# First layer of a two-layer adaLN transformer: experts in two halves of columns, a shorter choice of tokens, row-scaled merged tokens and five unread products

## The chip, the cores and the metric

One Trainium2 chip, 8 cores on two dies of four. Each core runs the same program for itself; no core waits for another. The time is that of the slowest core, in microseconds of the device. All data are fp32 in this part of the kernel.

## What is computed

Two layers over `x` of 2 x 2048 x 128. Each layer is an attention and a mixture of experts, with layer norms modulated by six vectors of 128 (`sa, ca, ga, sb, cb, gb`) between them. The change lies in the first layer's experts, which choose tokens (each of 32 experts takes, of the 2048 tokens of a batch entry, the 8 with the largest share; the kernel handles them as four groups of 512):

```python
h = _layernorm(x) * (1 + cb) + sb
logits = einsum('bsd,ed->bse', h, gate_w) + gate_b
probs = softmax(logits, axis=-2)                 # over the tokens
vals, idx = top_k(probs over the tokens, 8)      # per expert
merged = sum of the chosen tokens of h, each times its probability
hid = gelu([merged, 1] @ w1)                     # per expert, 128 -> 512
o = [hid, 1] @ w2                                # per expert, 512 -> 128
out[token] += o * probability                    # back to the chosen tokens
x = x + gb * out
```

The second layer (attention with normalised queries and keys, 8 experts of which each token takes 2) follows and is not touched.

## The kernel before

The program is written out by hand for five engines, with a semaphore for each hand-over; on each engine the order of the lines is the order of the work. Tensors of the first layer: `X` (tokens), `VX` (normalised tokens and a column of ones), `LOGIT`, `REST` and `EXPL` (three parts of `Z`, each 128 rows of expert and group by 512 tokens), `SC` (the shares of the chosen tokens, zero elsewhere), `ST` (`SC` turned), `W1` and `W2` (all experts' weights, resident), `VQ` (a zeroed tensor in which every 32nd column holds a value, so that a window of 32 columns is a stationary operand with one expert's vector in one column).

The first layer ends as follows, each step waiting for the one before. TensorE makes the logits of 32 experts in four groups of rows (`LOGIT`). VectorE takes the 8 largest of each row (`GTOP`), gathers the four groups' candidates on 32 rows (`CAND`), takes their 8 largest (`TOP`), marks the kept ones in five operations (`LEFT`, `CAND`, `KEPT`), copies them back to the four groups (`KEPTG`, four copies that also carry minus the maximum in column `K0`), and marks the chosen tokens among the 512 logits of each row by a replacement and a comparison (`REST`). ScalarE makes the exponential and its sum (`EXPL`, `ESUM`), TensorE adds the sums of the four groups (`FOURS`), VectorE takes the reciprocal (`RSUM`) and the product `SC`. TensorE turns `SC`, ScalarE copies it out (`ST`), and TensorE sums the merged tokens and, with the ones, the sum of shares, in four column groups. VectorE copies both (`MG`, `MGSUM`), TensorE turns both while it adds the four column groups (`QUARTERS`), and VectorE applies the modulation columns and writes `MGT` into every 32nd column of `VQ`.

The first expert product (line 1677) runs over 8 rounds of 4 experts, side by side in four column groups of the array, 512 columns each, into one PSUM bank. ScalarE copies it to `HROW`, TensorE turns it in four transposes (L1685), VectorE adds the bias (`HPRE`), ScalarE applies Gelu into the stepped columns of `VQ` (`HE`). The second product (L1695) runs over 32 experts by 4 parts of 128, again in four column groups, after waits for the four loads of `W2`. `OROW`, `REORDER` and `OE` bring the result back to the rows of `SC`, L1708 spreads it to the tokens, and the second layer begins (L1177).

Beside this thread TensorE turns three of the second layer's modulation rows (L1451) after the first product, POOL computes the signs and sizes of that layer's gates (`gates`) and small constants after `MGT`, and SyncE issues the loads of `W2` as their place comes free (the last one when the logits are done), then the second layer's weights after `OE`. `modulation(MOD1, 1)` on ScalarE copies the second layer's modulation out of PSUM after the logits. An fp32 product shows as two records of TensorE, a transpose as one.

## Time and profile before

| | us |
|---|---|
| Median of 3 runs | 309.29 (309.09 to 319.42) |
| The profiled execution | 310.42 |
| Its slowest core's span (core 5) | 308.7 |
| Spans of the eight cores | 302.8 to 308.7 |
| TensorE busy on core 5 | 238.3 (77%) |
| VectorE busy | 206.0 (67%) |
| ScalarE busy | 152.7 (49%) |
| POOL busy | 88.7 (29%) |

The profiled execution's time contains the span of its slowest core and some 1.7 us around it. A share of busy time is a mean over stages that differ; the part that the change touches lies between 98 and 132 us of the span. In the rows further down, times are us from the start of the span, PE is TensorE, PEld its weight loads, DVE VectorE, ACT ScalarE, POOL GpSimd and SPq the queue of SyncE. PEclk is the granted clock as a share of 2.4 GHz, 0.50 being 1.2 GHz.

### The profile page before, as it was taken

Reading aid. Unit: us, or ns where it says so; the run is one execution under the profiler, and the core shown is the slowest. Engines: PE = TensorE matmul, PEld = TensorE weight load, DVE = VectorE, ACT = ScalarE, POOL = GpSimd, SP = SyncE. Lnnn points to the kernel's source line nnn. Section 1 sums busy time; section 2 is a strip of 40 time slices with the busy share of each in tenths; the row PEclk is TensorE's granted clock in tenths of the full one; section 3 lists DMA queues with packets and bytes.
Section 4 is the critical chain, followed back from the end, with each engine's and each line's share of the span. In section 5 each row is a group of like instructions: output and inputs, shape, how many; then the busy total and the mean of one; then the engine's idle time right before and its main releaser. Section 6 shows DMA issues by size and latency. Waiting matters only on the chain.

```text
span 308.7 us, 4850 instructions; the slowest of 8 cores (302.8 to 308.7 us)
## 1 busy us (share of the span) xinstructions
PE 238.3 (77%) x1664; PEld 155.7 (50%) x1664; DVE 206.0 (67%) x641; ACT 152.7 (49%) x280; POOL 88.7 (29%) x103
## 2 busy tenths in 40 slices
PE   0539799999993388934866699786789999999983
PEld 0217556554440233834756533232457888777761
DVE  0899976488454530079794857879567777877773
ACT  2438166434544202003658779888525456545450
POOL 6259242634411050014320006767530000500000
PEclk9999699999998559975557758999977999999996
DMA  6999910006019940061000003445300430000001
GB/s 135 274 339 338 323 42 2 2 0 255 18 34 307 306 172 2 4 146 75 1 0 0 3 0 104 105 139 169 104 0 1 138 138 2 0 0 2 0 0 34
DMA packets 9287, 28.66 MB, mean 93 GB/s; under 512 B 1128, under 2 KB 3624, under 8 KB 8240
## 3 DMA queue, kind: packets, MB, share of 16 engines
q1 hardware_dynamic: 9264, 28.36, 29.2%
q8 instruction: 13, 0.21, 0.3%
q14 instruction: 10, 0.08, 0.1%
HBM read 28.08 MB, written 0.28 MB: 92 GB/s over the span
## 4 chain that ended last, share of the span: by engine, by line
PE 44%; DVE 32%; ACT 10%; issue 5%; DMA 4%; POOL 3%; DVEq 0%; SPq 0%; ACTq 0%
PE pair L1865 7%; PE pair L1556 5%; PE pair L1567 4%; DVE STATS L938 4%; PE pair L1876 4%; DVE PROB L1386 4%; PE pair L1677 3%; DVE PROB L1283 3%; ACT HPART L898 3%; DVE HPART L1380 2%; PE pair L1695 2%; PE pair L1796 2%; DVE MV L947 2%; ACT PROB L873 2%; DMA WMOD<-in_wmod 2%
## 5 line engine op out<-in xcount | busy, mean ns | idle before, releaser
L1865 PE MATMUL pair<-FTPART,WPART 128*128 128x512 f32 x192 | 50.9, 404 | 0.4 <-DVE RL L1337 0.4
L659 POOL TENSOR_TENSOR WPART<-WG,WPART 128x512 fp32r<-128x512 f32 x24 | 31.1, 1322 | 68.7 <-ACT WPART L909 36.4
L574 POOL TENSOR_TENSOR RSTD<-VAR,HALF 128x4 f32<-128x4 f32 x25 | 26.4, 1056 | 69.8 <-DVE VAR L952 69.7
L1865 PEld LDWEIGHTS pair<-FTPART,WPART 128*128 128x128 f32 x192 | 37.6, 196 | 8.7 <-issue 0.4
L898 ACT ACTIVATE HPART<-PROB 128x512 fp32r<-128x512 f32 x32 | 20.3, 634 | 32.8 <-DVE PROB L1386 32.8
L873 ACT ACTIVATE PROB<-pair 128x1024 f32<-128x1024 f32 x34 | 32.4, 1028 | 5.7 <-PE pair L1796 4.0
L1380 DVE TENSOR_TENSOR HPART<-PROB,HPART 128x512 fp32r<-128x512 f32 x32 | 23.3, 729 | 16.3 <-ACT HPART L898 15.4
L1876 PE MATMUL pair<-HPART,WPART 128*128 128x512 f32 x96 | 28.6, 407 | 3.7 <-DVE HPART L1380 3.7
L1283 DVE TENSOR_TENSOR PROB<-PROB,MASK 128x128 f32<-128x128 f32 (+1 forms) x34 | 22.1, 671 | 6.2 <-ACT PROB L873 6.2
L1796 PE MATMUL pair<-PROB,VQ 128*32 128x512 f32 (+15 forms) x256 | 19.7, 421 | 6.7 <-DVE PROB L1283 6.4
L1386 DVE TENSOR_TENSOR PROB<-pair,PROB 128x512 f32<-128x512 f32 x32 | 21.9, 684 | 2.6 <-PE pair L1865 2.5
L1876 PEld LDWEIGHTS pair<-HPART,WPART 128*128 128x128 f32 x96 | 17.7, 192 | 9.9 <-DVE HPART L1380 6.7
L903 ACT ACTIVATE PROB<-pair 128x512 f32<-128x512 f32 x32 | 18.7, 585 | 1.1 <-PE pair L1865 1.1
L682 ACT ACTIVATE ZA<-H,SHIFT,RSTD 128x128 f32<-128x128 f32 x16 | 6.6, 480 | 19.2 <-POOL SHIFT L582 19.2
L1556 PE MATMUL pair<-LATE,SECOND 128*128 128x512 f32 x32 | 15.4, 612 | 0.0
L1731 PE MATMUL pair<-WQKV,FT 128*128 128x128 f32 x32 | 11.1, 448 | 5.3 <-ACT FT L820 3.3
L1796 PEld LDWEIGHTS pair<-PROB,VQ 128*32 128x32 f32 x256 | 6.6, 111 | 17.0 <-DVE PROB L1283 11.0
L1567 PE MATMUL pair<-LATE,SECOND 128*128 128x512 f32 x32 | 14.4, 592 | 0.0
L739 ACT ACTIVATE LATE<-pair,FIRST 128x512 f32<-128x512 f32 x16 | 11.0, 687 | 5.9 <-PE pair L1556 5.7
L1781 PE MATMUL pair<-SCRATCH,KPAIR 64*128 64x512 bf16 (+15 forms) x128 | 12.8, 307 | 0.9 <-ACT PROB L873 0.9
L1456 PE MATMUL pair<-IDENT,Z 128*128 128x128 f32 x32 | 6.1, 325 | 8.4 <-ACT Z L682 6.2
L1717 PE MATMUL pair<-IDENT,ZA 128*128 128x128 f32 x16 | 4.4, 430 | 9.9 <-ACT ZA L682 9.9
(249 smaller groups left out, 452.4 us busy)
## 6 DMA issues: line engine op xcount, KB each, us to landing
W<-in_w SPq DMA_DIRECT2D x4, 2048.0 KB, 22.0
LATE<-in_w SPq DMA_DIRECT2D x4, 2048.0 KB, 12.3
WG<-in_wg SPq DMA_DIRECT2D x8, 256.0 KB, 2.8
WG<-in_wu SPq DMA_DIRECT2D x8, 256.0 KB, 3.3
WG<-in_wd SPq DMA_DIRECT2D x8, 256.0 KB, 3.8
VQ<-shares SPq DMA_DIRECT2D x8, 256.0 KB, 3.3
X<-in_x SPq DMA_DIRECT2D x4, 256.0 KB, 8.1
WMOD<-in_wmod SPq DMA_DIRECT2D x2, 384.0 KB, 18.1
```

The source lines that it names most:

```text
L574: rstd = pool.tensor_tensor(RSTD[:, g, :], VAR[:, g, :], HALF[:, :], ALU.pow)
L659: i = pool.tensor_tensor(WPART[1][:, m % RING, k, :], WG[:, m % 2, k, :], WPART[0][:, m % RING, k, :], ALU.subtract)
L873: act.activation(PROB[:, u % 4], PAIRS[u % 3][:, :, :], ACT.Exp, scale=SIM_SCALE).then_inc(s_p, 1)
L898: act.activation(HPART[0][:, k % HALVED, :], HS[:, k % HIDDEN, :], ACT.Copy).then_inc(s_hhi, 1)
L1283: dve.tensor_tensor(first, first, mask, ALU.mult).then_inc(s_pm, 1)
L1380: dve.tensor_tensor(HPART[1][:, k % HALVED, :], HS[:, k % HIDDEN, :], HPART[0][:, k % HALVED, :], ALU.subtract).then_inc(s_hlo, 1)
L1386: dve.tensor_tensor(HS[:, n % HIDDEN, :], up_bank(n), SILU[:, n % 2, :], ALU.mult).then_inc(s_hs, 1)
L1556: pe.matmul(BANK[2 + c % 2], F1W[:, P * c:P * (c + 1)], XNT[:, GW * g:GW * (g + 1)], start=True, stop=True).then_inc(s_f1, 1)
L1567: i = pe.matmul(ffn_bank(g), F2W[:, c, :], GH[:, g % 2, c, :], start=(c == 0), stop=(c == FC - 1))
L1796: i = pe.matmul(BANK[6 + q][32 * h:32 * (h + 1), GW - w:GW], VQ[:, kt, QH * q + h, :], PROB[:, u % 4, bank, at:at + w], start=(kt == 0), s ...
L1865: i = pe.matmul(bank, WPART[w][:, m % RING, k, P * c:P * (c + 1)], FTPART[f][:, :], start=(step == 0), stop=(step == 2))
L1876: i = pe.matmul(out_bank(m), WPART[w][:, m % RING, 2, P * c:P * (c + 1)], HPART[f][:, n % HALVED, :], start=(c + step == 0), stop=(c == FC ...
```

## The change

- **Experts in halves.** The first product is made for columns 0 to 255 of all experts into one bank, then for 256 to 511 into another. The turn of the first half's hidden rows stands inside the second half, after its third round; the turn of the second half's stands inside the second product. The second product runs over parts 0 and 1 of all experts, then over parts 2 and 3. Bias, Gelu and the copy to `HROW` are made by halves too. `MGT` gets a zeroed place of its own in `Z` (`MERGED`), since `VQ` is written while it is still read.
- **Choice.** Candidates are replaced by the highest number instead of the lowest, and one operation makes `KEPT` where four stood. Minus the maximum is copied to the groups by ScalarE. The comparison on `REST` becomes part of the operation that makes `SC`, and `SC` is no longer divided by the sum: POOL makes the identity times `RSUM` (`INVERSE`), TensorE multiplies by it where it turned `SC` before (true products in place of transposes), and `OE` is scaled by `RSUM`.
- **Merged tokens.** The modulation is applied by rows before the turn (a product with `MOD`'s row, a one-column copy `MGROW`, a scaled sum), one TensorE product turns the result, and a copy writes `MGT`.
- **Unread products.** Four products of `IDENT` with 512 columns of `X` after the logits, a fifth after the sum's product. Nothing reads them.
- POOL's `gates(MOD1, 1)` and the constants follow `INVERSE` and the zeroing of `MERGED`, no longer `MGT`.

```diff
@@ -298,12 +298,13 @@
         SIGNS = GH[:, 0].rearrange("p c n -> p (c n)")[:, 0:4 * P].rearrange("p (b d) -> p b d", b=4), Z[:, TILES - 4:TILES, :]
         STEPPED = VQ[:, :, :, ROUNDS - 1].rearrange("p t h -> p (t h)")
         WINDOWS = VQ[:, :, :, :].rearrange("p t h r -> p (t h r)")
-        MGT = STEPPED[:, 0:E0]
+        MERGED = Z[:, :, :].rearrange("p t d -> p (t d)")[:, 0:32 * (E0 + 1)]
+        MGT = MERGED.rearrange("p (n r) -> p n r", r=32)[:, 0:E0, ROUNDS - 1]
         HE = STEPPED.rearrange("p (i j c) -> p c j i", i=ROUNDS, j=COLG)
 
-        def window(n, i):
-
-            return WINDOWS[:, 32 * n + ROUNDS - 1 - i:32 * (n + 1) + ROUNDS - 1 - i]
+        def window(of, n, i):
+
+            return of[:, 32 * n + ROUNDS - 1 - i:32 * (n + 1) + ROUNDS - 1 - i]
 
         HROW = KTOK[:, :, :, :].rearrange("p g t f -> p (g t f)")[:, 0:FF]
         W2 = LATE[:, :].rearrange("p (e c o) -> p e c o", e=E0, c=FC)
@@ -481,6 +482,9 @@
 
             return slice(GT * g, GT * (g + 1))
 
+        def half_of(half, n):
+            return slice(n // 2 * half, n // 2 * (half + 1))
+
         def across(row, n=GT):
             return row.unsqueeze(1).to_broadcast([P, n, P])
 
@@ -638,7 +642,10 @@
             rsqrt("c", 3)
 
 
-            pool.wait_ge(s_mgt, 1)
+            pool.wait_ge(s_softmax, 2)
+            pool.tensor_scalar(INVERSE[:, :], IDENT[:, :], RSUM[:, :], None, ALU.mult).then_inc(s_softmax, 1)
+            pool.wait_ge(s_sc, 1)
+            pool.memset(MERGED, 0.0).then_inc(s_zero, 1)
             gates(MOD1, 1)
             for e in range(E1):
                 pool.memset(EIGHT[:, e:e + 1], float(e)).then_inc(s_const, 1)
@@ -790,17 +797,23 @@
 
             act.preload_act_table(ACT.Exp)
             modulation(MOD1, 1)
-            act.wait_ge(s_top, 8 + GROUPS)
+            act.wait_ge(s_top, 4)
+            for g in range(GROUPS):
+                i = act.activation(KEPTG[E0 * g:E0 * (g + 1), K0:K0 + 1], KEPT[:, g, K0:K0 + 1], ACT.Copy)
+            i.then_inc(s_softmax, 1)
+            act.wait_ge(s_softmax, 1)
             act.wait_ge(s_logit, 1)
             act.activation(EXPL, LOGIT, ACT.Exp, bias=KEPTG[:, K0:K0 + 1], accum_out=ESUM[:, :]).then_inc(s_expl, 1)
             act.wait_ge(s_str, 1)
             act.activation(ST[:, :, :].rearrange("p k e -> p (k e)"), BANK[1], ACT.Copy).then_inc(s_st, 1)
             act.preload_act_table(ACT.Gelu)
             act.wait_ge(s_mgt, 1)
-            act.wait_ge(s_eh, 1)
-            act.activation(HROW, BANK[2], ACT.Copy).then_inc(s_hrow, 1)
-            act.wait_ge(s_hpre, 1)
-            act.activation(HE, HPRE[:, :].rearrange("p (c j i) -> p c j i", c=FC, j=COLG), ACT.Gelu).then_inc(s_he, 1)
+            for half in range(HALVES):
+                act.wait_ge(s_eh, half + 1)
+                act.activation(HROW[:, half_of(half, FF)], BANK[2 + half][:, 0:FF // 2], ACT.Copy).then_inc(s_hrow, 1)
+                act.wait_ge(s_hpre, half + 1)
+                act.activation(HE[:, half_of(half, FC)], HPRE[:, :].rearrange("p (c j i) -> p c j i", c=FC, j=COLG)[:, half_of(half, FC)],
+                               ACT.Gelu).then_inc(s_he, 1)
 
             act.preload_act_table(ACT.Sqrt)
 
@@ -1118,58 +1131,58 @@
             dve.max(TOP[:, :], CAND[:, :]).then_inc(s_top, 1)
             dve.wait_ge(s_top, 3)
             dve.tensor_scalar(KEPT[:, :, K0], TOP[:, 0:1].to_broadcast([E0, GROUPS]), -1.0, None, ALU.mult)
-            dve.match_replace(LEFT[:, :], TOP[:, :], CAND[:, :], LOWEST).then_inc(s_top, 1)
+            dve.match_replace(LEFT[:, :], TOP[:, :], CAND[:, :], HIGHEST).then_inc(s_top, 1)
+
             dve.wait_ge(s_top, 4)
-            dve.tensor_tensor(LEFT[:, :], LEFT[:, :], CAND[:, :], ALU.not_equal).then_inc(s_top, 1)
+            dve.scalar_tensor_tensor(out=KEPT[:, :, 0:K0], in0=LEFT[:, :].rearrange("p (g k) -> p g k", g=GROUPS), scalar=-HIGHEST,
+                                     in1=CAND[:, :].rearrange("p (g k) -> p g k", g=GROUPS), op0=ALU.add, op1=ALU.add).then_inc(s_top, 1)
             dve.wait_ge(s_top, 5)
-
-            dve.tensor_tensor(CAND[:, :], CAND[:, :], LEFT[:, :], ALU.mult).then_inc(s_top, 1)
-            dve.wait_ge(s_top, 6)
-            dve.tensor_scalar(LEFT[:, :], LEFT[:, :], -HIGHEST, HIGHEST, ALU.mult, ALU.add).then_inc(s_top, 1)
-            dve.wait_ge(s_top, 7)
-            dve.tensor_tensor(KEPT[:, :, 0:K0], CAND[:, :].rearrange("p (g k) -> p g k", g=GROUPS),
-                              LEFT[:, :].rearrange("p (g k) -> p g k", g=GROUPS), ALU.add).then_inc(s_top, 1)
-            dve.wait_ge(s_top, 8)
             for g in range(GROUPS):
-                dve.tensor_copy(KEPTG[E0 * g:E0 * (g + 1), :], KEPT[:, g, :]).then_inc(s_top, 1)
-            dve.wait_ge(s_top, 8 + GROUPS)
+                dve.tensor_copy(KEPTG[E0 * g:E0 * (g + 1), 0:K0], KEPT[:, g, 0:K0]).then_inc(s_top, 1)
+            dve.wait_ge(s_top, 5 + GROUPS)
             dve.match_replace(REST, KEPTG[:, 0:K0], LOGIT, LOWEST).then_inc(s_top, 1)
-            dve.wait_ge(s_top, 9 + GROUPS)
-            dve.tensor_tensor(REST, REST, LOGIT, ALU.not_equal).then_inc(s_top, 1)
             dve.wait_ge(s_esum, 1)
-            dve.reciprocal(RSUM[:, :], BANK[2][:, 0:1]).then_inc(s_top, 1)
-            dve.wait_ge(s_top, 11 + GROUPS)
-            dve.scalar_tensor_tensor(out=SC, in0=EXPL, scalar=RSUM[:, :], in1=REST, op0=ALU.mult, op1=ALU.mult)\
+            dve.reciprocal(RSUM[:, :], BANK[2][:, 0:1]).then_inc(s_softmax, 1)
+            dve.wait_ge(s_top, 6 + GROUPS)
+            dve.scalar_tensor_tensor(out=SC, in0=REST, scalar=LOWEST, in1=EXPL, op0=ALU.is_equal, op1=ALU.mult)\
                 .then_inc(s_sc, 1)
 
             dve.wait_ge(s_mg, 1)
-            dve.tensor_copy(MG[:, :], BANK[3][:, 0:P])
-            dve.tensor_copy(MGSUM[:, :], BANK[3][:, P:P + 1].to_broadcast([P, P])).then_inc(s_mgc, 1)
+            dve.tensor_tensor(MG[:, :], BANK[3][:, 0:P], MOD[:, CB, :], ALU.mult)
+            dve.tensor_copy(MGROW[:, :], BANK[3][:, P:P + 1]).then_inc(s_mgc, 1)
+            dve.wait_ge(s_mgc, 1)
+            dve.scalar_tensor_tensor(out=MG[:, :], in0=MOD[:, SB, :], scalar=MGROW[:, :], in1=MG[:, :], op0=ALU.mult,
+                                     op1=ALU.add).then_inc(s_mgc, 1)
             dve.wait_ge(s_mgtr, 1)
-            dve.tensor_scalar(SHIFTED[:, :], BANK[4][:, E0:2 * E0], MODC0[:, 2:3], None, ALU.mult).then_inc(s_mgc, 1)
-            dve.wait_ge(s_mgc, 2)
-            dve.wait_ge(s_zero, 4)
-            dve.scalar_tensor_tensor(out=MGT, in0=BANK[4][:, 0:E0], scalar=MODC0[:, 1:2], in1=SHIFTED[:, :], op0=ALU.mult,
-                                     op1=ALU.add).then_inc(s_mgt, 1)
+            dve.wait_ge(s_zero, 5)
+            dve.tensor_copy(MGT, BANK[4][:, 0:E0]).then_inc(s_mgt, 1)
 
             masks()
             dve.wait_ge(s_second, 16)
             reordered = IDENT[:, :].rearrange("p (j r) -> p r j", j=COLG)[:, 0:ROUNDS, :]
             for g in range(GROUPS):
                 i = dve.tensor_copy(REORDER[:, g, :].rearrange("p (i j) -> p i j", j=COLG), reordered)
-            i.then_inc(s_reorder, 1)
+            i.then_inc(s_orow, 1)
+
+            def hidden_biased(half):
+
+                dve.wait_ge(s_ehtr, half + 1)
+                turned = BANK[6 + half][:, 0:FF // 2].rearrange("p (c j r) -> p c j r", j=COLG, r=P // COLG)[:, :, :, 0:ROUNDS]
+                dve.tensor_tensor(HPRE[:, :].rearrange("p (c j i) -> p c j i", c=FC, j=COLG)[:, half_of(half, FC)], turned,
+                                  B1T[:, :].rearrange("p (i j c) -> p c j i", j=COLG, c=FC)[:, half_of(half, FC)], ALU.add)\
+                    .then_inc(s_hpre, 1)
+
+            hidden_biased(0)
             dve.wait_ge(s_modt, 2)
             dve.tensor_copy(MODC[:, :], BANK[5].rearrange("p (k d) -> p k d", d=P)[:, 0:3, 0]).then_inc(s_modc, 1)
-
-            dve.wait_ge(s_ehtr, 1)
-            turned = BANK[6].rearrange("p (c j r) -> p c j r", c=FC, j=COLG)[:, :, :, 0:ROUNDS]
-            dve.tensor_tensor(HPRE[:, :].rearrange("p (c j i) -> p c j i", c=FC, j=COLG), turned,
-                              B1T[:, :].rearrange("p (i j c) -> p c j i", j=COLG, c=FC), ALU.add).then_inc(s_hpre, 1)
+            hidden_biased(1)
             dve.wait_ge(s_eo, 1)
             dve.tensor_tensor(OROW[:, :], BANK[0][:, 0:P], B2R[:, :], ALU.add).then_inc(s_orow, 1)
             dve.wait_ge(s_otr, 1)
             dve.wait_ge(s_mod, 4)
-            dve.tensor_tensor(OE[:, :], BANK[2][:, 0:P], MOD[:, GB, :], ALU.mult).then_inc(s_oe, 1)
+
+            dve.scalar_tensor_tensor(out=OE[:, :], in0=BANK[2][:, 0:P], scalar=RSUM[:, :], in1=MOD[:, GB, :], op0=ALU.mult, op1=ALU.mult)\
+                .then_inc(s_oe, 1)
             hd_at = lambda g: lambda t: H[:, GT * g + t, :]
 
             def spread_added(g):
@@ -1652,11 +1665,20 @@
                               skip_group_check=True)
             i.then_inc(s_lg, 1)
 
+            def unread(products):
+
+                for _ in range(products):
+                    pe.matmul(BANK[5], IDENT[:, :], X[:, 0:GT, :].rearrange("p t d -> p (t d)"), start=True, stop=True)
+
+            pe.wait_ge(s_x3, GROUPS)
+            unread(4)
             pe.wait_ge(s_expl, 1)
             pe.matmul(BANK[2][:, 0:1], FOURS[:, :], ESUM[:, :], start=True, stop=True).then_inc(s_esum, 1)
+            unread(1)
+            pe.wait_ge(s_softmax, 3)
             pe.wait_ge(s_sc, 1)
             for k in range(GT):
-                i = pe.transpose(BANK[1][:, P * k:P * (k + 1)], SC[:, P * k:P * (k + 1)], IDENT[:, :])
+                i = pe.matmul(BANK[1][:, P * k:P * (k + 1)], SC[:, P * k:P * (k + 1)], INVERSE[:, :], start=True, stop=True)
             i.then_inc(s_str, 1)
             pe.wait_ge(s_st, 1)
             for t in range(TILES):
@@ -1665,38 +1687,46 @@
                 i = pe.matmul(BANK[3][r:r + E0, 0:P + 1], ST[:, k, E0 * g:E0 * (g + 1)], VX[:, t, :], start=(t < COLG),
                               stop=(t >= TILES - COLG), skip_group_check=True)
             i.then_inc(s_mg, 1)
-            pe.wait_ge(s_mgc, 1)
-            pe.matmul(BANK[4][:, 0:E0], MG[:, :], QUARTERS[:, :], start=True, stop=True)
-            pe.matmul(BANK[4][:, E0:2 * E0], MGSUM[:, :], QUARTERS[:, :], start=True, stop=True).then_inc(s_mgtr, 1)
+            pe.wait_ge(s_mgc, 2)
+            pe.matmul(BANK[4][:, 0:E0], MG[:, :], QUARTERS[:, :], start=True, stop=True).then_inc(s_mgtr, 1)
             pe.wait_ge(s_mgt, 1)
             pe.wait_ge(s_w1, 64)
 
-            for i in range(ROUNDS):
-                for j in range(COLG):
-                    e = COLG * i + j
-                    m = pe.matmul(BANK[2][32 * j:32 * (j + 1), :], window(e, i), W1[:, e, :],
-                                  start=(i == 0), stop=(i == ROUNDS - 1), skip_group_check=True)
-            m.then_inc(s_eh, 1)
+            def turn_hidden(half):
+
+                pe.wait_ge(s_hrow, half + 1)
+                pe.wait_ge(s_gates, 2)
+                for c in range(FC // 2):
+                    at = FF // 2 * half + P * c
+                    m = pe.transpose(BANK[6 + half][:, P * c:P * (c + 1)], HROW[:, at:at + P], IDENT[:, :])
+                m.then_inc(s_ehtr, 1)
+
+            for half in range(HALVES):
+                for i in range(ROUNDS):
+                    for j in range(COLG):
+                        e = COLG * i + j
+                        m = pe.matmul(BANK[2 + half][32 * j:32 * (j + 1), 0:FF // 2], window(MERGED, e, i), W1[:, e, half_of(half, FF)],
+                                      start=(i == 0), stop=(i == ROUNDS - 1), skip_group_check=True)
+                    if half and i == 2:
+                        turn_hidden(0)
+                m.then_inc(s_eh, 1)
             pe.wait_ge(s_mod, 4)
             modulation_columns(MOD1, BANK[5], (CB, SB, GB))
-            pe.wait_ge(s_gates, 2)
-            pe.wait_ge(s_hrow, 1)
-            for c in range(FC):
-                m = pe.transpose(BANK[6][:, P * c:P * (c + 1)], HROW[:, P * c:P * (c + 1)], IDENT[:, :])
-            m.then_inc(s_ehtr, 1)
-
-            pe.wait_ge(s_he, 1)
-            for q in range(4):
-                pe.wait_ge(s_w2[q], 16)
-                for i in range(ROUNDS // 4 * q, ROUNDS // 4 * (q + 1)):
-                    for c in range(FC):
+
+            for half in range(HALVES):
+                pe.wait_ge(s_he, half + 1)
+                for i in range(ROUNDS):
+                    if half == 0 and i % (ROUNDS // 4) == 0:
+                        pe.wait_ge(s_w2[i // (ROUNDS // 4)], 16)
+                    for c in range(FC // 2 * half, FC // 2 * (half + 1)):
                         for j in range(COLG):
                             n = (COLG * i + j) * FC + c
-                            m = pe.matmul(BANK[0][32 * j:32 * (j + 1), 0:P], window(n, i), W2[:, COLG * i + j, c, :],
+                            m = pe.matmul(BANK[0][32 * j:32 * (j + 1), 0:P], window(WINDOWS, n, i), W2[:, COLG * i + j, c, :],
                                           start=(i + c == 0), stop=(i == ROUNDS - 1 and c == FC - 1), skip_group_check=True)
+                    if half == 0 and i == 2:
+                        turn_hidden(1)
             m.then_inc(s_eo, 1)
-            pe.wait_ge(s_reorder, 1)
-            pe.wait_ge(s_orow, 1)
+            pe.wait_ge(s_orow, 2)
             pe.matmul(BANK[2][:, 0:P], REORDER[:, :, :].rearrange("p g e -> p (g e)"), OROW[:, :], start=True, stop=True)\
                 .then_inc(s_otr, 1)
 
```

## Rows read from the trace of the kernel before

**Rows 1.** The cores: span, mean granted clock

```profile
core 5: 308.7 us, clock 0.869
```

**Rows 2.** Busy time by stretch, core 5, clock, DMA share, GB/s

```profile
98.50:105.40 6.90, 0.59 (x2) 0.50 (x2) 6.31 (x23) 2.30 (x11) 0.00 (x0) 0.50 1.02 306
105.40:111.50 6.10, 4.12 (x40) 3.02 (x40) 1.07 (x5) 1.88 (x2) 0.00 (x0) 0.50 0.91 344
111.50:115.00 3.50, 3.50 (x20) 0.87 (x24) 1.32 (x8) 0.00 (x0) 3.16 (x4) 0.50 0.01 5
...
115.50:120.40 4.90, 4.90 (x49) 1.28 (x42) 0.00 (x0) 0.00 (x0) 0.50 (x10) 1.00 0.01 3
120.40:122.70 2.30, 1.07 (x7) 0.62 (x7) 0.52 (x2) 0.99 (x2) 0.00 (x0) 1.00 0.00 0
```

**Rows 3.** The chain that ended last, core 5: start, us, what

```profile
97.28 1.20 PE pair L1651 x8
...
101.30 0.19 DVE LEFT L1123
...
102.14 0.16 DVE KEPTG L1134
...
104.62 0.76 DVE SCRATCH L1142
...
105.43 1.13 PE pair L1659 x4
...
107.23 1.99 PE pair L1665 x32
109.24 0.29 DVE MG L1146
...
111.50 8.92 PE pair L1677 x64
...
122.78 7.24 PE pair L1695 x256
```

**Rows 4.** Timeline, exponential and sum's product

```profile
102.93 0.72 ACT L795 ACTIVATE Z<-Z,KEPTG 128x512 f32<-128x512 f32 x1 [2.93 <-DVE KEPTG L1134]
...
103.56 0.19 ACT L795 ACTIVATION_READ_ACCUMULATOR Z<-Z,KEPTG 128x1 f32 x1
...
103.79 0.59 PE L1656 MATMUL pair<-ESUM,FOURS 128*128 128x1 f32 x2 [5.34 <-ACT Z L795]
```

**Rows 5.** Timeline, weight loads of line 1677, four products of line 1488

```profile
112.36 0.20 PEld L1677 LDWEIGHTS pair<-W,VQ 128*32 128x32 f32 x4 [0.66 <-issue]
...
113.21 0.20 PEld L1677 LDWEIGHTS pair<-W,VQ 128*32 128x32 f32 x4 [0.66 <-issue]
...
115.90 0.12 PEld L1677 LDWEIGHTS pair<-W,VQ 128*32 128x32 f32 x4 [0.31 <-issue]
...
116.33 0.12 PEld L1677 LDWEIGHTS pair<-W,VQ 128*32 128x32 f32 x4 [0.31 <-issue]
...
46.46 1.16 PE L1488 MATMUL pair<-VO,LATE 128*128 128x128 f32 x8
```

**Rows 6.** POOL's groups by line: busy us, mean ns

```profile
L570 POOL MEMSET VQ<- 128x4096 f32 x1 | 3.5, 3512 | 0.0
...
L589 POOL TENSOR_SCALAR Z<-Z 128x256 f32<-128x256 f32 x1 | 0.9, 852 | 0.0
```

**Rows 7.** Timeline, TensorE between the two expert products

```profile
120.30 0.55 PE L1451 MATMUL pair<-IDENT,MOD 128*128 128x128 f32 x3
...
121.25 0.63 PE L1685 MATMUL pair<-IDENT,KTOK 128*128 128x128 f32 x4 [0.40 <-ACT KTOK L801]
```

**Rows 8.** Core 0, groups by line: the first expert product

```profile
L1677 PE MATMUL pair<-W,VQ 128*32 128x512 f32 x64 | 10.0, 792 | 0.7 <-DVE VQ L1152 0.7
```

**Rows 9.** Core 0, busy time by stretch, before the logits

```profile
91.50:94.90 3.40, 0.79 (x8) 0.56 (x12) 1.11 (x4) 0.95 (x2) 0.54 (x1) 1.00 1.06 361
```

**Rows 10.** Line 659 on POOL, 512 columns: shortest, median, longest ns

```profile
L659 POOL TENSOR_TENSOR WPART<-WG,WPART x24: 1267/1312/1742, 184.7 to 268.7; 128x512 fp32r<-128x512 f32 x24
```

6 lines of the change are left out of this document (3 added, 3 removed).

## Prediction

> **What bounds the kernel now.** I read the cores first: eight independent programs, spans of 302.8 to 308.7 us, core 5 the slowest [rows 1]. Then the granted clock and busy time by stretch [rows 2]: from 98.5 to 105.4 us (the choice of tokens) TensorE is busy 0.59 of 6.90 us and its clock is at 0.50, the lower level (1.2 GHz); it is still 0.50 from 111.5 to 115.0, while the first expert products run without a gap, and 1.00 (2.4 GHz) only after. Then the chain of work from 98 to 131 us [rows 3]. It is one thread: logits, eleven steps of VectorE, the exponential, turned weights, merged tokens, first expert product (8.92 us), a pass through ScalarE, TensorE, VectorE and ScalarE, second product (7.24 us). Nothing else ends last in between, and no transfer does, so a microsecond taken out here moves all that follows, which the diff leaves alone.
>
> **The choice.** Before, the replaced candidates were ready at 101.30; four operations stood from there to the copies at 102.14 [rows 3], one stands after: 0.84 us becomes 0.21, a saving of 0.6. The copies to groups took 0.79 (102.14 to 102.93). The exponential no longer waits for them: ScalarE copies four single columns as soon as the maximum is there. The nearest row is its one-column accumulator read, 0.19 us [rows 4]. Overlapped they take 0.4, one behind the other 0.8; I take 0.55 and start the exponential at 101.85 instead of 102.93. It and its sum take 0.82 (102.93 to 103.75), so the sum is there at 102.7, 1.05 earlier. On VectorE the copies begin at 101.5, the replacement over 512 columns ends about 103.1, and the comparison that followed it (0.69) is now part of the last operation. That no longer carries the wait.
>
> **Unread products.** Four stand in TensorE's order ahead of the sum's product, so they delay it if they end after 102.7. One has two records of 512 columns. In the first expert product four records side by side are 0.85 us apart at the lower level and 0.43 at the upper one [rows 5]; a lone product is thus 1.71 or 0.86. From the logits' end (98.5) four end at 101.9 at the upper and 105.3 at the lower level. They leave no gap behind the logits. The first expert product was gapless too, and the clock came up between 3.5 and 4.0 us after its start at 111.5 [rows 2, 3]; 3.6 us from the start of the logits (97.3) are 100.9. Until then 1.4 products run at the lower level, after it 2.6 at the upper one, and the end is 103.1. That this one delay repeats is a choice; the two ends above are my bounds. The sum's product took 0.59 at the lower level [rows 4], I take 0.4, done at 103.6. Reciprocal 0.2, last operation 0.76 [rows 3]: 104.6 instead of 105.38, **-0.8** (bounds -1.3 and +1.3). The fifth unread product (103.6 to 104.5) ends inside that wait. POOL's scaled identity starts at 103.8; half of the 256-column row of 0.85 is 0.43 [rows 6], it ends about 104.35 and is hidden by 0.25 us. Without that cover it costs what it lasts.
>
> The GPSIMD Engine Reference of the Trainium skill says in its table under section 1 that POOL's SBUF interfaces are shared with VectorE, with contention where a VectorE instruction has two SBUF inputs. The last operation has two such inputs and runs beside the scaled identity.
>
> **Turned weights.** Four transposes (1.13 us at the lower level) become four true products of two records. Four such products of 128 columns took 1.16 at the upper level [rows 5]: **0**. At the lower one about 2.0, +0.9.
>
> **Merged tokens.** 32 records in 1.99 us at the lower level [rows 3]; eight steps of 129 columns are 1.72 of it and would be 0.86: **-0.9**. Between them and the expert product stood 2.26 us (109.24 to 111.50). Now: product with the modulation row 0.29 (the copy's price), one-column copy 0.1, scaled sum 0.29, one TensorE product instead of two 0.4 (two took 1.07 of the chain), copy of 32 columns 0.22, hand-overs 0.13, in sum 1.45: **-0.8** (at the lower level -0.6). POOL's zeroing of 1,056 columns is a quarter of the 4,096 that took 3.51 us [rows 6]: 0.9, in a stretch in which POOL is idle and over 2 us before it is needed. It moves ahead of POOL's gate signs, but these were started by the finished merged tokens before and now start sooner; only layer 1 waits for them. SyncE's queue is not touched: the last quarter of the second weights still goes out at the logits, and transfers had ended by 111.5 [rows 2], before the second product's new start.
>
> **Experts in halves.** At the upper level eight rounds of two steps of 0.43 are 6.88 instead of 8.92. The columns are the same in number, the weight loads double. The second product has records of 128 columns, four times as many loads per column, and took 7.24 where its columns alone are 6.88, so I add 0.1. The first half's hidden rows are turned inside the second half: half of the 0.63 of four transposes, 0.35 [rows 7]. Its bias and Gelu run under the rest of that half. Between the products stood 2.3 us (120.46 to 122.78); what is left are the three modulation transposes, 0.55 [rows 7], with a hand-over 0.6. Start to start: 11.28 becomes 6.88 + 0.1 + 0.35 + 0.6 = 7.95: **-3.35**, of which 2.0 are the clock's and 1.35 the overlap's. The second product takes the other turn: **+0.4**. Its Gelu has 3.6 us of cover; if that were missing it would be one pass of about 1 us. The row scale moved into the output's last VectorE operation costs 0, one scalar more in one instruction.
>
> **Sum.** -0.8 + 0 - 0.9 - 0.8 - 3.35 + 0.4 = -5.45 us against the profiled execution (310.42, span 308.7): 305.0. The runs have a median of 309.29, 1.1 lower, so 303.8 on their scale. The time is that of the slowest of eight cores. Core 0's first expert product took 10.0 us [rows 8], so others gain up to 1.1 more than core 5; but each can miss the clock by itself, and the slowest is likelier one that did. I add 0.4: **304.2 us**, -1.6%. A few per cent, about 2, is what a measurement of this kernel tells from no change (303.1 and 315.5 us).
>
> **Rivals.**
> 1. *The clock is won and lost again before the expert product.* From the turned weights' end to its start lie some 3.3 us with 1.5 busy. For it: core 0 fell to the lower level after a stretch of 3.40 us with 0.79 busy [rows 9]. Against: 1.07 busy of 2.30 between the two products kept 1.00 [rows 2]. It lies between the two. The price is what the lower level cost, 2.0: 304.2 + 2.0 = 306.2. Chance 0.2.
> 2. *The unread products do not bring the clock up (the change does not do what it says) and delay what follows.* They end at 105.3, the sum at 105.9, the fifth at 107.6, the turned weights at 109.6 instead of 106.56: +3.0. Merging saves 0.6, the halves 1.35 and cost 0.4: +1.5, so 310.8 us, slower than before. It decides from the point where the clock is still low when the exponential's sum is there (102.7). For it: TensorE was at 0.50 for the whole of 6.1 us with two thirds busy (105.4 to 111.5) [rows 2]. Against: those two thirds had gaps, the new stretch has none. Chance 0.08.
> 3. *More than the sum.* If the slowest core is one that took 10.0 us, the gain is 1.1 larger, and without my 0.4: 302.7. For it the rows of core 0; against, the slowest now is core 5 with 8.9 [rows 1, 3, 8]. Chance 0.17.
> 4. *Scaled identity waits for the last VectorE operation.* It would end 0.45 after 104.6, about 0.5 us later than summed: 304.7. For it: POOL's 512-column operations took from 1,267 to 1,742 ns, so something does hold them [rows 10]; against, their median is 1,312. Chance 0.1.
> This fourth is the case by the table of the GPSIMD Engine Reference of the Trainium skill; by it the sum would be -4.95.
>
> **Numbers.** The forecast (303.2 to 305.5) has 0.45, the rivals 0.2, 0.08, 0.17, 0.1. Faster by over 2% takes rival 3 and a little of the forecast: 0.25. Slower by over 2% needs a loss that no row shows: 0.02. The range of 8 in 10 leaves out rival 2 and the far end of rival 3: 302.0 to 307.5.
>
> **What the new profile would show.** Step by step: clock 1.00 before the exponential's sum; sum's product at its heels; last VectorE operation ending about 0.8 us nearer to the logits; merged tokens in 1.1 us; 1.45 us from there to the experts; first product at 1.00 from its first record, 7.3 us with the turn; 0.6 us between the products; second product 7.6 us; nothing changed behind. Wrong is the forecast if the clock is 0.50 at the expert product's start, if TensorE still runs unread products when the sum is ready by over 1 us, or if the stretches behind give the time back.

## The result, and the profile after

| | before | after |
|---|---|---|
| Median of 4 runs | 309.72 us (309.09 to 319.42) | 304.64 us (304.18 to 307.91) |
| Profiled execution | 310.42 | 304.68 |
| Spans of the eight cores | 302.8 to 308.7 | 299.4 to 303.0 |
| TensorE busy, core 5 | 238.3 | 237.4 |

The ratio is 0.9889 [0.9847, 0.9931]: 3.4 us faster, within 2%. Ten more runs of the same kernel, told of below, gave 0.9877 [0.9849, 0.9905], or 3.8 us. Ratios and mean spans (not medians) leave out executions in which one die ran slower than the other or that took over 1.5% more than the fastest of their kernel, and the trace of the five unread products in the kernel before (308.91 us) is of such a one. The forecast was 304.2 us, 5.1 below the median it had.

The two slowest cores of the changed kernel:

```profile
core 5: 303.0 us, clock 0.878
core 6: 302.9 us, clock 0.861
```

Core 5 is again the slowest. The chain that ended last on it (start, us, what), beside [rows 3]:

```profile
95.33 1.93 PE pair L1664 x8
97.26 4.80 PE pair L1671 x8
102.06 0.19 PE pair L1676 x2
102.28 0.18 DVE RSUM L1145
102.55 0.97 POOL INVERSE L646
103.57 1.17 PE pair L1681 x8
104.77 0.61 ACT SCRATCH L808
105.42 1.13 PE pair L1687 x32
...
107.37 0.42 PE pair L1691 x2
...
108.08 4.96 PE pair L1708 x88
113.03 0.37 PE pair L1701 x2
113.40 2.30 PE pair L1708 x40
115.70 0.48 PE pair L1464 x3
116.18 1.45 PE pair L1724 x48
```

Two lines are new kinds of link. Line 1671 is the four unread products. On this core they end together with the exponential: its sum was ready at 101.81 and the sum's product (line 1676) started at 101.90; that start is no later than without unread products (4.64 us behind the logits' end, 4.67 to 4.70 without them, below). And line 646 is POOL's scaled identity, which was to be hidden. Lines 1708 and 1701 are the first expert product in its two halves with the first half's turn between; three modulation transposes (line 1464) are all that is left between it and the second product (line 1724).

Busy time and granted clock by stretch on core 5 (us, busy time and count on PE, PEld, DVE, ACT and POOL, then PEclk, DMA share, GB/s), beside [rows 2]:

```profile
93.60:97.20 3.60, 2.73 (x13) 0.67 (x12) 0.00 (x0) 2.67 (x6) 0.00 (x0) 0.50 1.00 278
97.20:99.60 2.40, 2.40 (x7) 1.16 (x4) 2.12 (x7) 0.85 (x6) 0.00 (x0) 0.50 1.05 287
99.60:101.90 2.30, 2.30 (x6) 0.80 (x5) 2.06 (x11) 1.62 (x6) 0.00 (x0) 1.00 0.99 313
103.50:108.10 4.60, 2.67 (x46) 2.10 (x46) 0.99 (x5) 1.88 (x2) 4.30 (x6) 1.00 0.98 328
108.10:115.70 7.60, 7.60 (x131) 4.21 (x132) 1.47 (x9) 0.70 (x2) 0.63 (x11) 1.00 0.17 71
116.20:123.80 7.60, 7.60 (x258) 6.97 (x258) 0.42 (x2) 1.60 (x2) 0.00 (x0) 1.00 0.02 4
```

The logits still run at the lower level (0.50). The clock is at the upper level from 99.6, 2.3 us into the unread products, and stays there through the choice, the merged tokens and both expert products. Before, the same work ran at 0.50 up to 115.0. On all eight cores the level is 1.00 from at most 3.4 us behind the logits' end to the end of the second expert product. Five others came up as core 5 did, 2.1 to 3.4 us behind the logits' end; cores 1 and 7 were at 1.00 when the logits ended, and there the unread products had only to keep it.

The timeline around the exponential (start, us, engine, line, operation, idle time before and its releaser), beside [rows 4]:

```profile
100.12 0.84 ACT L802 ACTIVATE KEPTG<-KEPT 32x1 f32<-32x1 f32 x4 [2.07 <-DVE LEFT L1134]
100.99 0.72 ACT L806 ACTIVATE Z<-Z,KEPTG 128x512 f32<-128x512 f32 x1
101.90 0.34 PE L1676 MATMUL pair<-ESUM,FOURS 128*128 128x1 f32 x2
102.37 0.67 DVE L1147 SCALAR_TENSOR_TENSOR SCRATCH<-Z 128x512 f32<-128x512 f32 x1
102.55 0.96 POOL L646 TENSOR_SCALAR INVERSE<-IDENT,RSUM 128x128 f32<-128x128 f32 x1 [10.41 <-DVE RSUM L1145]
```

ScalarE's four one-column copies stand one behind the other, 0.84 us. POOL's operation starts 0.18 us after VectorE's last one (line 1147) and ends 0.47 us after it (103.51 against 103.04).

**How two traces are compared below.** A *stretch* is the time from the end of the last logits record to the first addition of the experts' result to X (132.51 before, 126.34 after, on core 5); the *remainder* is from there to the core's last instruction. Both are given as the mean of the eight cores of the one profiled execution. Before, the stretch was 34.33 (33.66 to 35.15) and the remainder 174.07. After, they are 29.22 (29.07 to 29.61) and 175.29. So the stretch gave 5.1 us, and the remainder took 1.2 back. The logits ended at 97.04 and 96.71.

### The profile page after: what moved, and what is told of

It is laid out like the page before. It is cut to its first block, busy times and chain, and to the rows that moved or that the text cites. A ratio compares the mean times of both kernels' runs of the same rounds, so it can differ in the third digit from the quotient of the medians.

```text
span 302.9 us, 5007 instructions; the slowest of 8 cores (299.4 to 303.0 us)
## 1 busy us (share of the span) xinstructions
PE 241.4 (80%) x1740; PEld 158.9 (52%) x1740; DVE 204.4 (67%) x638; ACT 154.1 (51%) x286; POOL 90.3 (30%) x105
## 4 chain that ended last, share of the span: by engine, by line
PE 41%; DVE 32%; ACT 10%; issue 5%; DMA 5%; POOL 4%; SPq 1%; DVEq 0%; ACTq 0%; POOLq 0%
PE pair L1895 6%; PE pair L1569 5%; DVE STATS L951 5%; PE pair L1580 5%; PE pair L1906 4%; DVE PROB L1399 4%; DMA X<-in_x 3%; ACT HPART L911 3%; PE pair L1826 3%; DVE PROB L1296 3%; DVE HPART L1393 2%; PE pair L1724 2%; PE pair L1708 2%; DVE MV L960 2%; POOL RSTD L578 2%
## 5 line engine op out<-in xcount | busy, mean ns | idle before, releaser
L1761 PE MATMUL pair<-WQKV,FT 128*128 128x128 f32 x32 | 12.1, 480 | 5.3 <-ACT FT L833 3.3
L951 DVE BATCH_NORM_STATS2 STATS<-X 128x6 f32<-128x128 f32 x48 | 10.4, 280 | 2.5 <-DMA X<-in_x 1.7
```

## The experiments

Where the time went was plain from the trace; open were four questions. What is each part worth? Is the clock's gain safe, or can it be lost between the choice and the experts (the first rival)? Why did the scaled identity take 0.96 us? And is the loss in the remainder real? The theory was that of the prediction: the unread products carry the gain through the clock, the shorter chain and the halves add about 1 us each.

**The unread products taken away.**

```diff
-            unread(4)
             pe.wait_ge(s_expl, 1)
             pe.matmul(BANK[2][:, 0:1], FOURS[:, :], ESUM[:, :], start=True, stop=True).then_inc(s_esum, 1)
-            unread(1)
```

> The changed kernel without its five unread products. They are not read, so the output is whole. From the end of the logits to the first addition to X the changed kernel takes 29.1 us on most cores, the one before 34.3 in the mean. Theory (the unread products bring the clock up before the sum's product, and that carries most of the gain): clock 0.50 from before the logits until some 3.5 us into the first expert product, merged tokens back at 1.95 us instead of 1.09, products by the scaled identity about 2.0 instead of 1.16, first expert product 9 to 10 us instead of 7.6; the stretch becomes 32.6 us and the kernel 308.1. Rival (the shorter chain alone did it, the clock would have come up anyway): stretch 29 us, kernel 304.6.

307.10 us, ratio 0.9961 [0.9928, 0.9994]. Stretch 33.08 (32.80 to 33.28), remainder 174.12. Core 1 by stretch:

```profile
97.40:103.00 5.60, 0.62 (x6) 0.50 (x2) 4.42 (x19) 2.48 (x11) 0.00 (x0) 0.50 0.95 293
103.00:110.50 7.50, 4.66 (x42) 3.66 (x42) 1.42 (x6) 1.88 (x2) 5.85 (x16) 0.50 0.81 306
110.50:114.40 3.90, 3.84 (x36) 1.78 (x40) 1.16 (x9) 0.00 (x0) 0.00 (x0) 0.50 0.02 4
114.40:120.00 5.60, 5.60 (x98) 2.91 (x90) 0.26 (x1) 0.71 (x2) 0.00 (x0) 0.99 0.00 0
```

The clock is at the lower level until the first expert product has run for about 4 us, as before. So it is on all eight cores, but for core 4, which was at 1.00 up to 98.8, in the choice, and fell then. The sum's product stood 4.67 to 4.70 us behind the logits' end without unread products and 4.58 to 5.22 with them: four cost the chain nothing on four cores (1, 5, 6 and 7), and 0.1 to 0.5 on the others. They are worth 3.9 us of the stretch (33.08 - 29.22); everything else in the change is worth 1.25 (34.33 - 33.08).

**The unread products alone, in the kernel before.**

```diff
...
+            pe.wait_ge(s_x3, GROUPS)
+            unread(4)
             pe.wait_ge(s_expl, 1)
             pe.matmul(BANK[2][:, 0:1], FOURS[:, :], ESUM[:, :], start=True, stop=True).then_inc(s_esum, 1)
+            unread(1)
```

> The kernel before with the five unread products put in as the change has them, and nothing else. Theory: clock 1.00 at the transposes of SC and from there to the end of the second expert product; first expert product 6.9 us instead of 8.5 to 10.0, merged tokens 1.1 instead of 1.95, transposes 0.65 instead of 1.11, the two turning products 0.4 shorter: 4 us less, stretch 30.3 us, kernel 305.6. Rival (the idle stretches of the longer chain of before let the clock fall again): stretch 33 to 34, kernel 308 to 309.

307.90 us, ratio 0.9950 [0.9909, 0.9991]. On six cores the stretch was 30.42 to 30.46, 3.9 us less than before; on core 4 it was 32.16 and on core 7 34.21. Its cores, a good one and the slowest:

```profile
core 2: 299.1 us, clock 0.910
...
core 7: 307.2 us, clock 0.880
```

Core 7 by stretch shows the first rival:

```profile
97.00:100.20 3.20, 3.20 (x8) 1.14 (x6) 2.91 (x13) 1.39 (x8) 0.00 (x0) 1.00 0.96 302
100.20:103.60 3.40, 1.51 (x5) 0.52 (x4) 3.13 (x10) 0.81 (x2) 0.00 (x0) 0.99 0.98 308
103.60:109.70 6.10, 4.13 (x40) 3.02 (x40) 1.04 (x5) 1.88 (x2) 0.00 (x0) 0.50 0.96 355
109.70:113.80 4.10, 4.07 (x20) 0.99 (x24) 1.34 (x8) 0.00 (x0) 3.73 (x9) 0.50 0.03 8
```

The clock was at the upper level, TensorE was then busy 1.51 of 3.40 us, and from 103.6 on the clock is at 0.50 again, until after the expert product's start. Core 4 lost it later, as its first expert product began (107.8). In the old chain the sum's product starts 5.34 us behind the logits' end, 0.6 later than in the changed kernel. That this is what loses the clock here is likely, not shown. Over the six runs behind the ratio the mean span of a core was 2.7 us below that of before (301.7 to 304.4), and the kernel gained only 1.5 by its ratio: the slowest core sets the time, and in the traced execution it is one that lost the clock.

**The experts in one piece.** The first product in one pass over 512 columns, one copy of its rows, one turn, one Gelu, the second product in the old order; all else as changed.

```diff
-            for half in range(HALVES):
...
-                        m = pe.matmul(BANK[2 + half][32 * j:32 * (j + 1), 0:FF // 2], window(MERGED, e, i), W1[:, e, half_of(half, FF)],
+                    m = pe.matmul(BANK[2][32 * j:32 * (j + 1), :], window(MERGED, e, i), W1[:, e, :],
```

> The changed kernel with the expert products in one piece again, as before: 512 columns in one bank, one copy, four transposes, one bias, one Gelu, second product over the experts in one pass. All else as changed. Theory (the halves are worth their overlap, 1.35 less the second turn 0.4): first product 6.9 us, 2.4 us between the products, second 7.2; stretch 30.1 us, kernel 305.6. Rival (the halves give it back in doubled weight loads): stretch 29.1, kernel 304.6.

305.15 us, ratio 0.9877 [0.9832, 0.9923]. Stretch 30.16 (30.00 to 30.36), remainder 174.09. Core 6's chain:

```profile
107.97 7.12 PE pair L1690 x64
...
115.91 0.64 PE pair L1698 x4
...
117.45 7.24 PE pair L1708 x256
```

The products are 7.1 and 7.2 us and the gap between them 2.4, where the halves have 7.62, 7.70 and 0.41. Halving is worth 0.9 us of the stretch (30.16 - 29.22); in the kernel's time it can't be told from nothing.

**The scaled identity on ScalarE.**

```diff
-            pool.wait_ge(s_softmax, 2)
-            pool.tensor_scalar(INVERSE[:, :], IDENT[:, :], RSUM[:, :], None, ALU.mult).then_inc(s_softmax, 1)
...
+            act.wait_ge(s_softmax, 2)
+            act.activation(INVERSE[:, :], IDENT[:, :], ACT.Copy, scale=RSUM[:, :]).then_inc(s_softmax, 1)
```

> The changed kernel with the scaled identity made by ScalarE, which is idle then, instead of POOL. In the changed kernel's trace POOL took 0.96 us for it and ended 0.47 us after VectorE's last operation. Theory (it ends last and holds the turned weights): ScalarE takes about 0.3 us, the operation of VectorE ends last, stretch 28.6 us, kernel 304.2. Rival (the fifth unread product or the last VectorE operation sets the start): no difference.

305.18 us, ratio 0.9889 [0.9853, 0.9926]; not told apart from the changed kernel. The operation took 0.40 us and ended ahead of VectorE's:

```profile
102.71 0.40 ACT L806 ACTIVATE INVERSE<-IDENT,RSUM 128x128 f32<-128x128 f32 x1 [0.68 <-DVE RSUM L1145]
```

On six cores the stretch fell to 28.64 to 28.68, 0.4 less than the changed kernel's lowest 29.07: that is what the late POOL cost. Cores 4 and 6 took 30.19 and 30.29, having lost the clock at the start of the first expert product. Core 6:

```profile
103.40:107.80 4.40, 2.63 (x43) 2.06 (x42) 0.88 (x5) 1.88 (x2) 4.10 (x5) 1.00 0.95 357
107.80:111.20 3.40, 3.31 (x32) 1.58 (x36) 1.38 (x9) 0.00 (x0) 0.81 (x11) 0.50 0.54 227
```

Here TensorE was busy 2.63 of 4.40 us, and yet the level fell at 107.8. In the changed kernel 2.67 of 4.60 kept it. What decides between two stretches so alike, no run here shows.

**What the scaled identity costs by itself.** The changed kernel, with the same operation twice more and once with a constant, into an unread tile, after the merged tokens' zeroing.

```diff
...
             pool.memset(MERGED, 0.0).then_inc(s_zero, 1)
+            pool.tensor_scalar(SPARE[:, 0, :], IDENT[:, :], RSUM[:, :], None, ALU.mult)
+            pool.tensor_scalar(SPARE[:, 1, :], IDENT[:, :], RSUM[:, :], None, ALU.mult)
+            pool.tensor_scalar(SPARE[:, 2, :], IDENT[:, :], 2.0, None, ALU.mult)
```

> The changed kernel with three further operations on POOL behind the zeroing of the merged tokens' place, while VectorE stands idle: the scaled identity twice more into spare places (128 columns, multiplier from RSUM), and once with a constant multiplier. The scaled identity itself took 0.96 us beside VectorE's last operation, which reads two SBUF inputs; I had put it at 0.43, half of a 256-column row. Theory A (it is slow by itself, because its multiplier is read per partition): the two repeats take 0.9 us or more, the one with a constant 0.45. Theory B (it was held by VectorE's operation, as the GPSIMD Engine Reference of the Trainium skill has it for a VectorE instruction with two SBUF inputs): all three take 0.45 to 0.5 us.

One execution, 304.41 us, stretch 29.20. POOL on core 6:

```profile
102.94 0.97 POOL L647 TENSOR_SCALAR INVERSE<-IDENT,RSUM 128x128 f32<-128x128 f32 x1 [9.54 <-DVE RSUM L1149]
...
104.81 0.60 POOL L650 TENSOR_SCALAR SPARE<-IDENT,RSUM 128x128 f32<-128x128 f32 x1
105.40 0.60 POOL L651 TENSOR_SCALAR SPARE<-IDENT,RSUM 128x128 f32<-128x128 f32 x1
105.97 0.52 POOL L652 TENSOR_SCALAR SPARE<-IDENT 128x128 f32<-128x128 f32 x1
```

The same instruction takes 0.60 alone and 0.97 beside VectorE's last operation: 0.37 us is the company, and 0.17 the error of halving a 256-column row (0.43). The first one also differs in that POOL had stood idle for 9.54 us before it. Such a wait costs nothing that can be seen: the zeroing of `MERGED` took 0.98 us behind 9.64 us of idle time (identity on ScalarE, core 6) and 0.97 straight behind another operation (here). The theory that VectorE holds it was right in kind, and its 0.45 to 0.5 for the repeats too low. The table under section 1 of the GPSIMD Engine Reference of the Trainium skill says that POOL's SBUF interfaces are shared with VectorE, with contention where a VectorE instruction has two SBUF inputs. The trace agrees: VectorE's operation has two, and the one that ran beside it is the slow one.

**Fewer and more unread products.** `unread(4)` becomes `unread(2)` and `unread(6)`.

> The changed kernel with two unread products after the logits instead of four, the fifth kept. Theory (gapless work long enough brings the clock up; two products are over 1 to 2.5 us before the sum's product and may not): the clock stays at 0.50 on some of the eight cores, their stretch is 33 us, and the others have 29.0; kernel 306 to 307. Rival (two do as well): stretch 29.0 on all cores, kernel as changed, 304.6.

305.69 us, ratio 0.9929 [0.9899, 0.9959]. Five cores had a stretch of 29.06 to 29.10, as with four; cores 1, 4 and 3 had 30.32, 31.78 and 32.90. Core 3:

```profile
97.20:100.20 3.00, 3.00 (x5) 1.11 (x4) 2.74 (x11) 1.65 (x10) 0.00 (x0) 0.50 1.02 289
100.20:103.60 3.40, 1.86 (x6) 0.63 (x5) 2.21 (x9) 1.46 (x6) 1.13 (x2) 1.00 0.95 299
103.60:113.80 10.20, 8.35 (x80) 5.25 (x83) 2.07 (x12) 1.88 (x2) 4.72 (x15) 0.50 0.57 220
```

The expectation had the clock stay at 0.50 on such a core. It did come up and was lost again as the turned weights began; on cores 1 and 4 it fell near that point too, at 101.7. So with two products the level was 1.00 in the wait on every core, but three did not keep it.

> The changed kernel with six unread products after the logits instead of four. Theory (they stand ahead of the sum's product and cost one for one when late): the sum's product starts 6.0 to 6.9 us after the logits' end instead of 4.6 to 5.2, the clock is up on all cores, the stretch is 30.5 to 30.9 us, kernel 306. Rival (TensorE's work there is hidden by the exponential anyway): no difference.

307.59 us, ratio 0.9976 [0.9932, 1.002]. The sum's product came 5.74 to 6.72 us behind the logits' end instead of 4.6 to 5.2, so over 1 us too late, and the mean stretch was 31.98, 2.8 more than with four. The delay is 1.6 of it (6.3 against 4.8 us, means of the cores). The rest is the clock, lost on six cores at the first expert product's start; core 3:

```profile
103.00:109.20 6.20, 3.99 (x47) 2.50 (x45) 1.72 (x7) 1.88 (x2) 5.21 (x6) 1.00 0.79 299
109.20:112.70 3.50, 3.49 (x36) 1.84 (x40) 1.25 (x8) 0.00 (x0) 0.66 (x11) 0.53 0.02 5
```

More work ahead of the chain did not make the clock safer for what came after. Why six cores lost it here and none with four was not settled.

**The gaps filled.** Two more unread products of 256 columns, one after the products by the scaled identity, one after the merged tokens; in the changed kernel, in the one with the identity on ScalarE, and in the kernel before with the five (there a third one of 128 columns too, ahead of the first expert product). If the idle pieces between the choice and the experts decide, this should mend the cores that lost the clock.

```diff
...
             i.then_inc(s_str, 1)
+            unread(1, GW // 2)
...
             i.then_inc(s_mg, 1)
+            unread(1, GW // 2)
```

> Changed kernel with the same two further unread products, the scaled identity still on POOL. Theory: clock kept on all cores in every execution, stretch 29.1 us, kernel at most 0.5 us faster than the changed one, with less spread between executions. Rival: they delay ScalarE's copy and VectorE's rows, stretch 29.5, kernel 0.4 slower.

305.18 us, ratio 0.9882 [0.9833, 0.9931]; stretch 29.09 (29.06 to 29.14). There was nothing left to mend, and nothing was lost: the fillers fit in the waits.

> Changed kernel with the scaled identity on ScalarE and two further unread products of 256 columns: one after the products by the scaled identity, one after the merged tokens, where TensorE stands idle 0.7 and 1.1 us. In the run with ScalarE alone two of eight cores lost the clock between the fifth unread product and the first expert product and took 30.2 us for the stretch, the others 28.65. Theory (the idle stretches lose it; 0.43 us of work in each fits into them): clock 1.00 from the unread products to the end of the second expert product on all cores, stretch 28.7 us everywhere, kernel 303.5 us. Rival (the two delay what follows and the clock was lost for another reason): stretch 29 or more, kernel as with ScalarE alone.

303.79 us, ratio 0.9857 [0.9822, 0.9892], the lowest of all; stretch 28.81 (28.65 to 29.13). No core lost the clock, where two had without the fillers; that is one profiled execution of each. It is the best version by its median, but its interval and that of the changed kernel overlap.

> The kernel before with the five unread products and three small ones more: 256 columns after the transposes of SC, 256 after the merged tokens, 128 after the two turning products. With the five alone, six of eight cores took 30.4 us for the stretch from the logits' end to the first addition; one lost the clock before its first expert product (32.2) and one never had it there (34.2). Theory (the idle stretches between the clock's rise and the expert product lose it, and the change keeps it since its chain is shorter): filled, all eight cores take 30.4 to 30.7 us and the kernel takes 0.985 to 0.990 of before, near the changed one. Rival (the loss has another cause, or the filling delays the chain): one or two cores lose it still, ratio 0.995.

304.31 us, ratio 0.9881 [0.9842, 0.9921]; stretch 30.61, seven cores 30.43 to 30.45 and core 5 31.75; remainder 173.94.

Core 5, the slowest here with 301.7 us, still lost the clock ahead of its first expert product (which ran from 107.6 to 114.7):

```profile
102.00:105.40 3.40, 3.40 (x38) 2.59 (x38) 0.00 (x0) 1.88 (x2) 0.00 (x0) 0.50 0.94 328
```

Eight unread products and not one other edit give the ratio of the whole change. The five alone gave 0.9950, with two cores hit instead of one. The two intervals just overlap, but all six executions here took at most 305.24 us, and nine of the ten with the five alone 305.75 or more: so the fillers are worth something, though they do not keep the clock on every core.

**The remainder again.** Both kernels as they are, for more profiles and runs.

> The changed kernel, unaltered, for a second trace and more runs beside its variants. Theory (the stretch from the logits to the first addition is 5.1 us shorter on the mean core and nothing behind it changes but a gap of 0.3 us in VectorE's stream): ratio to the kernel before 0.984 to 0.986. Rival (the slowest of eight cores catches less, since the clock can still be lost on one of them, or the later stages give time back): ratio 0.988 to 0.990, and in the trace one or two cores with a stretch near 31 us instead of 29.1, or a remainder over 174.5 us on the mean core.

> The kernel before, unaltered, for a second trace. Theory: stretch from the logits' end to the first addition 34.3 us in the mean (33.6 to 35.2), remainder of the span 174.1 us in the mean. Rival for the lost part of the gain (the first trace of before was a long one): its stretch stays 34.3 but logits' end and remainder add to 1 us less than in the first trace (97.05 and 174.07).

| mean of the eight cores, us | before | before again | after | after again |
|---|---|---|---|---|
| logits' end | 97.04 | 96.16 | 96.71 | 96.37 |
| stretch | 34.33 | 34.47 | 29.22 | 29.15 |
| remainder | 174.07 | 173.17 | 175.29 | 174.51 |

The second run of the changed kernel gave 304.56 us against 308.27. The stretch repeats within 0.15. The remainder moves by 0.8 to 0.9 between two executions of one kernel, but both of after's are above both of before's: means 174.90 and 173.62, +1.3. The variants blur this: the ten traces of the changed kernel and its variants have remainders of 174.1 to 175.3 (mean 174.7), the two traces of the kernel before and the two of kernels built on it 173.2 to 174.6 (mean 173.9), which is 0.7 and overlaps. The mean span of a core over the runs says the same from the other side: 304.4 to 304.8 before, 301.35 (4 runs) and 300.50 (7 runs) after. That is a gain of 3.0 to 4.3, where the stretch gave 5.1 to 5.3.

The same comparison for the variants says to which edits the loss belongs. The gain of the stretch is taken from 34.40, the mean of the two traces of before, and the gain of the span from the runs of before that were made beside each variant:

| | gain of the stretch, us | gain of the mean span, us | lost |
|---|---|---|---|
| changed kernel again | 5.25 | 4.25 | 1.0 |
| without unread products | 1.32 | 0.32 | 1.0 |
| experts in one piece | 4.24 | 3.28 | 1.0 |
| with fillers | 5.31 | 4.48 | 0.8 |
| with fillers, identity on ScalarE | 5.59 | 4.38 | 1.2 |
| kernel before with eight unread products | 3.79 | 3.74 | 0.05 |

By the scatter of the executions each loss is uncertain by some 0.3, and the stretch comes from one execution of each. The four variants in which cores lost the clock (losses of 0.6 to 1.6) are left out, since there the stretch differs between executions. Still, some 1 us is lost in every one of the five kernels with the shorter chain, also in the one without unread products, in the one without halves and in the one without POOL's scaled identity, and not in the one that has the unread products alone. So it goes with what those five share, the edits to the choice, the merged tokens, the output's scale and POOL's order of work; which of them was not tried.

A small part has a place. On core 5, VectorE in the second layer's input, after and before:

```profile
140.90 0.18 DVE L960 BATCH_NORM_AGGREGATE MV<-STATS 128x2 f32<-128x6 f32 x1
141.30 0.31 DVE L960 BATCH_NORM_AGGREGATE MV<-STATS 128x2 f32<-128x6 f32 x3 [0.22 <-issue]
```

```profile
147.06 0.38 DVE L947 BATCH_NORM_AGGREGATE MV<-STATS 128x2 f32<-128x6 f32 x4
```

Four instructions that ran back to back now have 0.22 us between the first and the second, on every core. It stands in all variants of the changed kernel (0.18 with the experts in one piece), whose way from the first addition to the last key transpose is 47.6 to 47.9 us, and in none built on the kernel before (46.8 to 47.4). So it comes with the edits that change the lists of VectorE and its neighbours, not with the clock or the unread products; which of them, and by what, was not tried. It accounts for some 0.3 to 0.5 of the 1.3. The attention stretch behind it was 37.90 and 37.48 before and 38.56 and 38.02 after, with 36.8 to 40.1 between single cores of any kernel; no run here tells a cause of its own in the change from chance.

## Why the prediction was right, and where it was not

On core 5, offsets from the logits' end, predicted by the prediction's sum and measured against the profiled execution of before:

| term | predicted | measured |
|---|---|---|
| the choice, to the turned weights' start | -0.8 | -0.66 (6.97 to 6.31) |
| turned weights to merged tokens' start | 0 | +0.05 |
| merged tokens | -0.9 | -0.86 (1.95 to 1.09) |
| merged tokens' end to experts | -0.8 | -0.75 (2.32 to 1.57) |
| first expert product and the turn, start to start | -3.35 | -3.25 (11.28 to 8.03) |
| second product | +0.4 | +0.51 (7.19 to 7.70) |
| behind it, to the addition | 0 | 0 |
| sum | -5.45 | -4.96 |

**The clock.** Right, and the delay chosen was close. The clock was to come up 2.4 us behind the logits' end and came up 2.3 behind it. Counted from the logits' start, as the prediction counted, it was 4.3 (95.33 to 99.6) and not 3.6, but the logits themselves took 1.93 us and not 1.20. The four unread products were to end 103.1 - 98.5 = 4.6 us behind the logits' end and ended at 4.80, the sum's product started at 4.64. That it fitted so well is luck in part: on the other cores the rise came between 2.1 and 3.4 us behind the logits' end, or ahead of it. Rival 2, that they would not bring the clock up, is refuted: all eight cores were at 1.00 before the choice ended, and without the unread products all eight were at 0.50 there.

**The choice.** Near in its sum (0.66 for 0.8), wrong in two of its sizes. The four copies took 0.84, the end of "one behind the other" and not the chosen 0.55, so the exponential began 0.74 earlier (4.47 to 3.73) and not 1.08. Against the sum that cost nothing, since the sum's product was to start at 4.6 anyway, behind the unread products; on core 5 the exponential was as late as they. The second size cost: the scaled identity was put at 0.43 with 0.25 of cover and took 0.96. VectorE's last operation ended 1.14 us nearer to the logits (6.92 to 5.78), more than predicted, but POOL then ended last. Rival 4 (chance 0.1), which had it end behind VectorE's and lose 0.5, is the order that happened, though it did not wait: it ran beside it, slowly. The run on ScalarE puts its price at 0.4 and the repeated operation shows its two causes. That the rival's sum, -4.95, is the measured -4.96 is chance, as the choice gave 0.66 where it had 0.3, and the other terms together 0.35 less than summed. The forecast's step "hidden by 0.25 us" is the one that failed here.

**Merged tokens, halves.** Each within 0.1 us. The first product with its turn took 7.62 where 7.33 was summed, and the gap 0.41 where 0.6 was. Of the -3.25, the experiment with the experts in one piece gives the halves 0.9 net of the longer second product (predicted 1.35 - 0.4); the clock gives the other part. The row scale in the output's last operation was put at nothing; that operation went from 0.29 to 0.35 us and the way to the addition stayed 2.54.

**Rival 1, the clock lost before the experts** (chance 0.2). It did not occur on any core of the changed kernel in either profile. But near variants show it: the unread products alone or with fillers in the kernel before, the identity on ScalarE, and two or six unread products, with 1.3 to 3.8 us on a core that it hit (predicted 2.0). The step "it lies between the two" was right; the margin is thin.

**Rival 3, more than the sum** (chance 0.17). Core 0's first expert product did gain more than core 5's, 10.0 to 7.63, as the rival had it; but the slowest core was again one that had had 8.9 before, and 302.7 was not reached. In the second trace of before core 5 itself took 10.0 (109.39 to 119.36) and was again the slowest, 306.1: the 1.1 us belong to an execution and not to a core.

**The step that failed for the total** is "nothing changed behind". The stretch gave 5.1 us and the kernel 3.4 to 3.8, and the rest of the span was some 1 us longer (1.3 in the traces of the two kernels). Of that, 0.3 to 0.5 shows in VectorE's gap and around it. The comparison of the variants ties the loss to the shorter chain and not to the clock or the unread products; its cause stays open. The prediction had taken 0.4 off for a core that misses the clock; none did in the traces, so its reason was not the one that held. That 304.2 lies so near to 304.64 is in part luck: the forecast is a gain of 5.1 us, a ratio of 0.984 to its own 309.29, and 0.989, a gain of 3.4, was measured.

## What to carry to other kernels

Where TensorE waits at the lower clock level for a chain on other engines, unread products that end as that chain does cost it 0.5 us at most and were worth 3.9 of 5.1 us here; six where four fit cost 2.8. Fill the short waits behind them as well: a gain that one core of eight misses is in part gone, and eight unread products with no other edit reached 0.988 where five had reached 0.995. A stretch that got shorter by 5 us and a kernel that got faster by 3.6 are two measurements, and only the second tells whether a further edit (the halves, 0.9 in the stretch, nothing that can be told in the time) was worth its code.
